# Two buffers for a list of far points, and a new order of the count, the list and the sums around it

### Which function is being tuned?

```python
x1 = silu(batch_norm(depthwise_conv(x)))
offset, mask = x1 @ off_w + off_b, softmax(x1 @ mask_w + mask_b)
samples = bilinear_sample(pad(x @ in_w + in_b), ref + grid + offset)
x = x + (samples * mask).sum(points) @ out_w + out_b
x = x + attention(layernorm(x)); x = x + moe(layernorm(x))
```

### Which lines change?

The list gets two buffers. VectorE's list no longer waits for ScalarE's copy but for the count's matmuls alone, and for the list two chunks before to have been taken; ScalarE's copy of the counts now waits for the list. The count moves from tap 18 to tap 15 of TensorE's turn, the list from the fifth point of the stencil to the fourth (the first chunk's stays), the sum of `fix` from tap 24 to 31, the projection from taps 27 to 33 to taps 35 to 41, the offsets from tap 32 to 30. ScalarE's copy of the projected chunk (`residual`) moves from the end of its turn into the next turn. VectorE's five looped turns are written out in the program.

```diff
@@ -63,10 +63,10 @@
 UNITS = len(UNIT_AT)
 
 BEGIN = 2
-AT_CONV, AT_FAR, AT_SAMPLES, AT_PROJECT, AT_OFFSETS = 4, 18, 24, 27, 32
-
-
-AT_LIST = 4
+AT_CONV, AT_FAR, AT_OFFSETS, AT_SAMPLES, AT_PROJECT = 4, 15, 30, 31, 35
+
+
+FIRST_LIST, AT_LIST = 4, 3
 
 
 AT_SILU = 5
@@ -214,7 +214,7 @@
         prod = sb("prod", [P, PROD, ROWS * G, CG])
         far_counts = sb("far_counts", [1, 2, FAR_COLS], I32)
         far_codes = sb("far_codes", [1, FAR_COLS])
-        far_list = sb("far_list", [1, LIST])
+        far_list = sb("far_list", [1, 2, LIST])
         far_list_i = sb("far_list_i", [1, LIST], I32)
 
 
@@ -642,7 +642,7 @@
             def count_out(k):
 
                 sc.wait_ge(fix_done, k + 1)
-                sc.wait_ge(far_mm, k + 1)
+                sc.wait_ge(listed, k + 1)
                 sc.sem_inc(act_waited, 1)
                 sc.activation(far_counts[:, bass.ds(k % 2, 1), :].rearrange("a s o -> a (s o)"),
                               pair[1][0:1, 0:FAR_COLS], ACT.Copy).then_inc(far_done, 1)
@@ -659,18 +659,21 @@
             def turn(j, conv_ahead):
                 prepare(j + 2)
                 clear_stencil(j)
+                if not isinstance(j, int) or j > 0:
+                    residual(j - 1)
                 signs_of(j + 2)
                 if conv_ahead:
                     silu(j + 3)
                 count_out(j + 2)
                 copy_out(j)
-                residual(j)
-
-            with sc.Fori(0, CHUNKS - 3) as j:
+
+            turn(0, True)
+            with sc.Fori(0, CHUNKS - 4) as j:
                 own.enter(j, TAPS)
-                turn(j, True)
-                own.leave(CHUNKS - 3)
+                turn(j + 1, True)
+                own.leave(CHUNKS - 4)
             turn(CHUNKS - 3, False)
+            residual(CHUNKS - 3)
 
             def residual_of(k, n0, n1):
                 at = k % 2
@@ -871,7 +874,6 @@
                 pe.wait_ge(corners_done, k + 1)
                 if not isinstance(k, int) or k > 0:
                     pe.wait_ge(far_done, k)
-                    pe.wait_ge(listed, k)
                 count = pair[1][0:1, 0:FAR_COLS]
                 by_corner = count.rearrange("p (g a b) -> p g a b", a=3, b=3)[:, :, 0:3:2, 0:3:2]
                 pe.matmul(count, ones[0:1, 0:1], far_codes[:, :], start=True, stop=False)
@@ -1333,7 +1335,7 @@
                 wait(off_done, k + 1)
                 wait(far_done, k + 1)
                 wait(listed, k + 1)
-                gp.tensor_copy(far_list_i[:, :], far_list[:, :]).then_inc(point, 1)
+                gp.tensor_copy(far_list_i[:, :], far_list[:, bass.ds(k % 2, 1), :].rearrange("a s o -> a (s o)")).then_inc(point, 1)
                 gp.tensor_scalar(place[:, :, GP:2 * GP], place[:, :, GP:2 * GP], float(ROWS), 0.0, ALU.add, ALU.add
                                  ).then_inc(point, 1)
                 gp.wait_ge(point, 2)
@@ -1507,7 +1509,6 @@
                                  bank[q % 2][:, :].rearrange("p (r c) -> p r c", r=ROWS),
                                  bias_all[:, 0:1, :].to_broadcast([P, ROWS, C]), ALU.add).then_inc(proj_out, 1)
 
-            n0 = own.n
             finish_silu(0)
             project_out(0)
             project_out(1)
@@ -1577,7 +1578,7 @@
                     else:
                         own.wait()
                         ve.sem_inc(hats_used, 1)
-                    if q == AT_LIST:
+                    if q == FIRST_LIST:
                         list_far(0)
                     if q == AT_SILU:
                         finish_silu(1)
@@ -1585,11 +1586,11 @@
                 own.wait()
 
             def list_far(k):
-                ve.wait_ge(far_done, k + 1)
-                if not isinstance(k, int) or k > 0:
-                    ve.wait_ge(list_taken, k)
+                ve.wait_ge(far_mm, k + 1)
+                if k >= 2:
+                    ve.wait_ge(list_taken, k - 1)
                 ve.sem_inc(dve_waited, 1)
-                ve.max(far_list[:, :], pair[1][0:1, 0:FAR_COLS]).then_inc(listed, 1)
+                ve.max(far_list[:, k % 2, :], pair[1][0:1, 0:FAR_COLS]).then_inc(listed, 1)
 
             def products(k, first, last):
 
@@ -1611,7 +1612,6 @@
 
             ve.sem_inc(res1_done, 1)
             first_stencils()
-            per = own.n - n0
             products(0, 0, BEGIN)
             for q in range(PCS):
                 ve.wait_ge(padded_out[q], 16)
@@ -1635,10 +1635,8 @@
                 fill(BEGIN)
 
             turn(0, True)
-            with ve.Fori(0, CHUNKS - 3) as j:
-                own.enter(j, per)
-                turn(j + 1, True)
-                own.leave(CHUNKS - 3)
+            for k in range(1, CHUNKS - 2):
+                turn(k, True)
             turn(CHUNKS - 2, False)
             products(CHUNKS - 1, BEGIN, UNITS)
             ve.wait_ge(res1_done, CHUNKS - 1)
```

### Where does the old version spend its time?

The page is one execution under the profiler, slowest core; times in us unless marked ns, Lnnn a source line. Parts: engine busy times, 40 slices in busy tenths (PEclk is TensorE's granted clock), DMA queues, the critical chain, the costliest instruction groups (busy, mean ns, idle before and its releaser), DMA issues.

```text
span 682.3 us, 11125 instructions
## 1 busy us (share of the span) xinstructions
PE 587.8 (86%) x3518; PEld 435.4 (64%) x3518; DVE 565.8 (83%) x1028; ACT 234.0 (34%) x343; POOL 338.8 (50%) x407
## 2 busy tenths in 40 slices
PE   5989969888879588689786779999999999989995
PEld 4567556565556465466564667767777778775774
DVE  4679999999999699789999999956777667654877
ACT  6064405307116107006207000144454444414431
POOL 7505794888578658748667960201222121114222
PEclk9889959999899789969979889999999999999998
DMA  7096403003003006000000000000000000004111
GB/s 190 34 344 216 130 0 108 4 3 110 0 2 111 0 1 251 22 1 3 0 1 4 1 1 1 0 1 1 1 1 1 1 0 1 1 1 125 40 39 47
DMA packets 26238, 30.71 MB, mean 45 GB/s; under 512 B 5572, under 2 KB 18324, under 8 KB 26196
## 3 DMA queue, kind: packets, MB, share of 16 engines
q1 hardware_dynamic: 24094, 29.77, 13.3%
q0 software_dynamic: 1408, 0.36, 0.6%
q10 hardware_dynamic: 694, 0.01, 0.1%
HBM read 25.07 MB, written 5.05 MB: 44 GB/s over the span
## 4 chain that ended last, share of the span: by engine, by line
PE 38%; POOL 15%; DVE 15%; DMA 14%; issue 12%; POOLq 3%; ACT 1%; DVEq 1%; SPq 0%; ACTq 0%
DMA got<-padded,cell_now 11%; PE banks L1013 9%; PE pair L993 8%; DVE prod L1605 7%; POOL got L1258 6%; PE pair L1081 4%; PE banks L1003 4%; PE banks L1119 4%; PE banks L894 4%; DVE stencil L1546 2%; POOL cell_now L1254 2%; PE pair L838 2%; DMA padded<-stage 1%; POOL place L1337 1%; POOLq L1314 1%
## 5 line engine op out<-in xcount | busy, mean ns | idle before, releaser
L894 PE MATMUL banks<-ident,prod 128*128 128x128 f32 x1440 | 219.7, 295 | 63.5 <-DVE prod L1605 61.8
L894 PEld LDWEIGHTS banks<-ident,prod 128*128 128x128 f32 x1440 | 174.1, 150 | 125.3 <-DVE prod L1605 101.1
L1605 DVE TENSOR_TENSOR prod<-shifted,stencil 128x1024 f32 (+3 forms) x208 | 216.0, 1079 | 0.1
L1363 POOL TENSOR_TENSOR rstd_now<-mv_now,neg_half 128x2 f32<-128x2 f32 x32 | 23.0, 718 | 119.0 <-DVE mv_now L1656 119.0
L838 PE MATMUL pair<-xg,dw_diag 128*128 128x512 f32 x144 | 73.9, 614 | 1.4 <-DVE xg L1417 1.4
L1258 POOL DMA_INDIRECT got<-padded,cell_now x44 | 63.6, 1446 | 19.0 <-issue 10.1
L1013 PEld LDWEIGHTS banks<-shifted 128*128 128x128 f32 x512 | 60.2, 192 | 8.1 <-issue 6.1
L1013 PE MATMUL banks<-shifted 128*128 128x128 f32 x512 | 63.3, 277 | 2.3 <-ACT shifted L714 1.4
L993 PE MATMUL pair<-shifted 128*128 128x512 f32 x128 | 60.6, 596 | 0.1
L1671 DVE TENSOR_REDUCE neg_max<-pair 128x1 f32<-128x1024 f32 x32 | 39.2, 1224 | 23.1 <-PE pair L993 22.0
L1538 DVE TENSOR_TENSOR outer<-hats 128x800 f32<-128x800 f32 x56 | 56.1, 1001 | 1.2
(11 more groups left out here) (250 smaller groups left out, 920.7 us busy)
## 6 DMA issues: line engine op xcount, KB each, us to landing
shifted<-padded SPq DMA_DIRECT2D x42, 256.0 KB, 4.0
shifted<-padded SPq DMA_DIRECT2D x14, 640.0 KB, 8.5
res<-in_x_dram SPq DMA_DIRECT2D x4, 512.0 KB, 6.2
padded<-stage SPq DMA_DIRECT2D x4, 512.0 KB, 11.2
stage<-in_L_ffn_W_dram SPq DMA_DIRECT2D x16, 128.0 KB, 2.2
out_dram<-res SPq DMA_DIRECT2D x16, 128.0 KB, 1.8
got<-padded,cell_now POOLq DMA_INDIRECT x44, 3.0
padded<-stencil SPq DMA_DIRECT2D x2, 228.0 KB, 2.6
```

The lines of the kernel that those rows point to most:

```text
L894: mm = pe.matmul(acc_of(c, r), prod[:, slot, r * G:(r + 1) * G, :].rearrange("p g c -> p (g c)"), ident[:, :], is_transpose=True, start=(t ...
L1605: ins = ve.tensor_tensor(prod[:, dx:dx + n, :, :], shifted[:, dx:dx + n, bass.ds(((c % HALF) * ROWS + dy) * G, ROWS * G), :], stencil_of[: ...
```

### How long did it take before?

| | |
|---|---|
| median of three runs | 685.37 us |
| the profiled execution | 684.17 us, span 682.3 us |
| PE (TensorE) | busy 587.8 us, 86% |
| DVE (VectorE) | busy 565.8 us, 83% |
| POOL (GpSimd) | busy 338.8 us, 50% |
| ACT (ScalarE) | busy 234.0 us, 34% |
| mean granted TensorE clock | 0.937 of full speed |

### Faster or slower?

Run time stayed within half a per cent, down by 0.3%.

The changed kernel takes 682.29 us (681.95 to 682.83, 6 runs) against 684.44 us (683.66 to 685.88, 6 runs) of the kernel before, measured beside it: a ratio of 0.997, with a 95% interval of 0.9958 to 0.9981. It is faster by 2.1 us, not by 11.4. The span of the profiled execution went from 682.3 to 680.4 us.

What follows compares the result with a forecast made beforehand. VectorE was taken to set the pace of the sampling stage; its two stalls, 5.94 + 5.96 = 11.9 us, less half a microsecond for GpSimd's slowing, gave 11.4 us gained and 674.0 us, range 671.5 to 678.5 us.

Steps and rivals of the forecast that it cites:

- both stalls before the list would go: VectorE, sampling stage: its waits of 5.94 and 5.96 us before the list vanish once both ties to GpSimd are cut.
- 11.4 us of the 11.9 would reach the end: Sampling stage: 11.9 us come off VectorE; half a microsecond is taken off, so the stage ends 11.4 us earlier.
- the term for GpSimd's slowing: GpSimd beside a busy VectorE: its end may move by 2 to 5 us; half a microsecond taken off the gain.
- seven taps of room would hide a wait of 2 to 3 us: TensorE's wait at tap 31 for GpSimd, 2 to 3 us, stays hidden because VectorE may run seven taps ahead.
- the sum's later place would help: Far points' sum on TensorE: tap 24 comes near 280 us, tap 31 near 287 us, 2 to 3 us before GpSimd.
- GpSimd's later chunks are light: End of the sampling stage: later chunks are light and the last turns VectorE's, so about 11.9 us reach the end.
- the written-out turns, the moved copy and the earlier count cost nothing: VectorE's written-out turns, the moved copy and the earlier count: no cost seen, nothing taken off the gain.
- the written-out program could stall VectorE, the way to a slower kernel: VectorE's program loading: 3.5 us in each of five turns, 17.5 us, would give 691 us; chance of slower 0.04.

### Why was the prediction wrong?

**The main cause.** The stage's end hangs on when GpSimd has the far points of the fourth of eight chunks. VectorE's two stalls before its list, 5.9 and 6.0 us, were a consequence of that chain. Taking them away left the chain in place and made it longer: GpSimd ended the fourth chunk at 299.9 us instead of 288.2. TensorE then waited 3.4 us for the third chunk's points and 9.4 us for the fourth's, both at tap 31 of its turn, and VectorE 9.9 us for TensorE, so of the 11.9 us only 1.9 reached the end of VectorE's products (433.5 us against 435.4) and the span (680.4 against 682.3 us).

With GpSimd's gathers left out and the rest of the change kept, VectorE waited for TensorE nowhere in the stage and the kernel took 669.1 us.

**What made GpSimd late.** An instruction of GpSimd that starts behind VectorE's list is, with few exceptions, held until VectorE is through the products and the stencil sum that follow: what otherwise takes about 1 to 2 us took 4.0 to 5.4 us. In the change such holds followed six of the seven lists within turns; two fell into the third chunk and cost it 6.9 of the 9.5 us that it grew. With nothing added but a wait of VectorE for its own list before it went on, all of these holds were gone, GpSimd ended the fourth chunk at 288.6 us beside a VectorE that never paused, nothing waited for far points, and the kernel took 674.2 us against 684.6 us before. That is close to the forecast of 674.0 us, but does not bear out its sum: this kernel has a wait that the change lacks, and it also lost holds in the first two chunks that the kernel before had.

The rest of the lateness, some 5 us, goes with the pauses of VectorE that were lost. With the sum of the far points put back at tap 24, VectorE stood again at the end of both chunks, both holds stayed, and the chunks took 61.0 and 50.9 us against 64.0 and 54.5: 6.5 us less. With the holds gone and no pause, they took 56.9 and 55.8 us, 2.5 and 4.3 us more than in the kernel before. Holds and pauses add up only roughly, for with the wait behind two lists alone the next list caught GpSimd instead (a hold of 4.4 us), and the kernel took 681.6 us.

Point by point:

- That both stalls before the list would go: right. The list waited for GpSimd nowhere in the changed kernel.
- That 11.4 us of the 11.9 would reach the end: wrong. 2.1 us did. The step that failed is the term for GpSimd's slowing. I had seen that it works faster beside a standing VectorE (0.26 us against 0.89 us for one sum), allowed 2 to 5 us for it and took off half a microsecond. It measured 11.6 us. I priced only the lost pause, from one sum, and missed that two lists would now fall onto running instructions of GpSimd's third chunk. Four such holds already stood in the trace of before, behind lists: 3.93 us at 89.04, 3.69 us at 137.76, 3.40 us at 340.67 and 3.78 us at 388.11 us.
- That seven taps of room would hide a wait of 2 to 3 us: the runs speak against it. A wait of TensorE of 3.43 us cost VectorE 2.6 us, and one of 9.45 us cost it 7.3 us, so the room covered 0.8 and 2.1 us. I had put at nothing what TensorE needs to catch up. It was busy without a gap from 246 to 258 us, with the held sum, the offsets and the projection among the taps, and it began at the lower of the clock's two levels. It had waited 2.67 us for VectorE until 238.23 us and for the far points from 241.02 us on; the granted clock was 0.50 to 0.55 (0.50 is 1.2 GHz) from 240 to 250 us, and four of its transposing matmuls took 1.06 us, against 0.66 us from 250 us on. With VectorE waiting for all its lists, where TensorE waited for no far points, the clock was back at the upper level from 244 us on. How much of the loss is the clock and how much the crowding was not separated.
- That the sum's later place would help: I counted on TensorE reaching tap 31 near 287 us, 2 to 3 us before GpSimd; it was 291.7 us, and GpSimd ended at 299.9 us. With the sum put back at tap 24 the kernel took 682.5 us, the same as with the change: GpSimd then ended the fourth chunk at 293.8 us, faster beside the VectorE that it held up. The place was worth nothing here.
- That GpSimd's later chunks are light: in part. The fifth and the eighth gather nothing, but the seventh took 62.1 us before and 59.0 us in the change, as long as the third and the fourth. It cost nothing, for TensorE waited for far points only twice.
- That the written-out turns, the moved copy and the earlier count cost nothing: borne out as far as it was measured. Undisturbed turns of VectorE last 47.8 to 48.0 us, as in the loop. With the gathers left out and all the rest of the change kept, the kernel took 669.1 us and VectorE waited for TensorE nowhere in the stage.
- That the written-out program could stall VectorE, the way to a slower kernel: no such stall shows in its waits, and two more packets of instructions were loaded in all (16 against 14 on one queue, 28 on the other in both).

The Trainium skill says in "SBUF — State Buffer", in the section "Who interferes with whom", that a VectorE instruction with two SBUF inputs contends with a GpSimd instruction that reads SBUF, and in the section "Summary: rules for kernel authors" that the second one to issue fully blocks until the first finishes. The trace agrees as far as the everyday cost goes: GpSimd's small sums take 0.22 to 0.29 us beside a standing VectorE and about 1 us beside a busy one, whose instructions last about 1 us. Behind a list it is not one instruction of VectorE but four in a row that GpSimd waits for, 4.28 us at 227.41 us; there the measurement goes beyond the rule.

### What carries over to other kernels?

A stall of the pacing engine that is released by a slower chain is a symptom: before counting it as a gain, follow the chain to its next consumer, and ask what the chain's own speed owes to the stall. Where VectorE and GpSimd work side by side, look in the trace for GpSimd instructions several times longer than their siblings and for what VectorE did as they began; a wait of 0.15 us on VectorE at that place gave back 8 us here. Room between two engines hides a wait only if the engine that waited can catch up, so look at what it has to do right behind the wait, and at which clock. When a delay depends on where one engine happens to be, removing two instances of it may only move it to a third, so remove the kind.

### What did the runs show that I had not expected?

- A GpSimd instruction that begins behind VectorE's list (an 8-largest search of one row, 0.45 us) is in most cases kept until VectorE's next stencil sum ends: 4.28 us at 227.41, 5.42 us at 179.47 us in the change, 3.73 and 3.98 us with the list at the fifth point. Two lists that met GpSimd at work held nothing, at 277.82 us in the change and at 281.13 us with the sums put back at tap 24. If VectorE waits for the list's own semaphore, the hold is gone. Why the list starts it, and why two lists did not, was not found; that the hold goes with the wait is shown in one kernel for all lists and in another for two of them.
- With both engines busy, the cost falls on GpSimd: its last sums took about 1 us in place of 0.22 to 0.29 us, while VectorE's turns only went from 47.5 us without any gathers to 47.8 us with them.
- Moving the list by one point and moving the sums by seven taps each left the time where it was (682.6 and 682.5 us against 682.3 us), while the ends of GpSimd's chunks moved by up to 6 us.
